# Matmuls whose result nobody reads in TensorE's two pauses of the first tile, and eight gathers spread among GpSimd's multiplications

### What does this kernel compute?

```python
e = jnp.stack([tbl_f[ids[:, f]] for f in range(39)], axis=1)      # 512 x 39 x 16
x0 = xk = e
for idx, (W, b) in enumerate([(w0, b0), (w1, b1), (w2, b2)]):     # 128 outputs each
    z = relu(jnp.einsum('bhd,bkd,hks->bsd', x0, xk, W) + b[None, :, None])
    if idx != 2:
        xk = z[:, :64]; direct.append(z[:, 64:])
    else:
        direct.append(z)
z = jnp.sum(jnp.concatenate(direct, axis=1), axis=-1)
h = jnp.maximum(jnp.concatenate([z, dense_ctx], axis=1) @ W_top1 + b_top1, 0.0)
h = jnp.maximum(h @ W_top2 + b_top2, 0.0)
y = h @ W_top3
```

### Which lines change?

PE waits until tile 0's rows are stored (`x0_stored[0]`), then issues 22 matmuls of 512 columns on the split weights of layer 0, written to the other accumulator, `acc[1]`, which nobody reads before it is started anew; then the contraction of layer 0 of tile 0; then 12 more such matmuls. Ahead of tile 0's turn nothing else changes. In that turn POOL has ten steps (four multiplications of layer 1, one of layer 0 of tile 1, five of layer 2). The ten gathers of the tile three ahead stood eight behind the fifth step, one behind the seventh and one behind the ninth; now there stand three behind the fifth, one behind each of the sixth to ninth, and three behind the tenth.

```diff
-FIRST_GATHERS_AFTER = [(0, 0)] * PL[1] + [(0, 8), (8, 8), (8, 9), (9, 9), (9, GJ), (GJ, GJ)]
+FIRST_GATHERS_AFTER = [(0, 0)] * PL[1] + [(0, 3), (3, 4), (4, 5), (5, 6), (6, 7), (7, GJ)]
...
+FIRST_IDLE, SECOND_IDLE = 22, 12
+assert WIDE * WIDE * LAYER == N and S[0] >= WIDE
...
+            def idle_products(count):
+
+
+                for _ in range(count):
+                    nc.tensor.matmul(acc[1][:, :], w_hi[0][:, 0, 0, :],
+                                     w_hi[0][:, 0:WIDE].rearrange("p i j s -> p (i j s)"), start=True, stop=True)
+
             pe.wait_ge(w_split, 3)
+            pe.wait_ge(x0_stored[0], STORED_INC)
+            idle_products(FIRST_IDLE)
             contract(0, 0, S[0], -S[0], PL[0], -PL[0], 0)
+            idle_products(SECOND_IDLE)
```

### Where does the old version spend its time?

How to read it: one execution, slowest core, us unless ns; L and a number is a source line. 1 busy time by engine, 2 the same in 40 slices (tenths; PEclk the granted TensorE clock), 3 DMA queues, 4 the chain that set the end, 5 groups by cost and what they waited for, 6 DMA issues and landing times.

```text
span 640.4 us, 7593 instructions
## 1 busy us (share of the span) xinstructions
PE 597.6 (93%) x2004; PEld 377.0 (59%) x2004; DVE 552.5 (86%) x498; ACT 348.0 (54%) x433; POOL 518.6 (81%) x340
## 2 busy tenths in 40 slices
PE   0069899999999999999999999999999999999998
PEld 0046566666656666666666666666666666666553
DVE  1379979999999999999999999999999999999550
ACT  3254636565564747466555747465655647465322
POOL 5678999989898998989899998989898956748250
PEclk9989999999999999999999999999999999999999
DMA  9678181644628091735637190825537180902000
GB/s 224 183 265 320 23 316 48 244 131 153 219 72 299 16 337 21 271 101 176 197 108 263 35 337 3 298 74 203 170 141 230 62 307 0 327 17 71 1 0 0
DMA packets 74957, 100.25 MB, mean 157 GB/s; under 512 B 16033, under 2 KB 30369, under 8 KB 74946
## 3 DMA queue, kind: packets, MB, share of 16 engines
q1 hardware_dynamic: 65248, 94.18, 42.8%
q10 hardware_dynamic: 4578, 4.66, 2.7%
q0 software_dynamic: 5120, 1.29, 1.7%
HBM read 94.10 MB, written 6.00 MB: 156 GB/s over the span
## 4 chain that ended last, share of the span: by engine, by line
PE 87%; POOL 8%; issue 2%; DMA 2%; SPq 1%; ACT 0%; POOLq 0%
PE acc L623 38%; PE acc L632 30%; PE acc L637 15%; POOL gathered L313 5%; POOL plain L322 3%; PE split L692 1%; DMA gathered<-tables,rows_now 1%; DMA x_scratch<-gathered 1%; PE split L647 1%; DMA ids_sb<-ids 0%; PE acc L647 0%; SPq L249 0%; PE xk_ps L647 0%; PE split L643 0%; PE xk_ps L697 0%
## 5 line engine op out<-in xcount | busy, mean ns | idle before, releaser
L322 POOL TENSOR_TENSOR plain<-x_pairs,xk_sb 128x1024 f32<-128x1024 f32 x144 | 341.0, 2393 | 44.2 <-ACT xk_sb L428 43.2
L423 ACT CAST prod_hi<-split 128x1024 fp32r<-128x1024 f32 x224 | 223.7, 1014 | 200.8 <-DVE split L536 197.6
L536 DVE TENSOR_TENSOR split<-x_pairs,xk_ps 128x1024 f32<-128x1024 f32 x224 | 273.3, 1227 | 34.6 <-DMA x_pairs<-x_scratch 8.0
L623 PE MATMUL acc<-plain,w_plain 128*128 128x512 f32 x608 | 286.3, 595 | 3.0 <-POOL plain L322 3.0
L545 DVE TENSOR_TENSOR prod_lo<-split,prod_hi 128x1024 fp32r<-128x1024 f32 x224 | 272.3, 1219 | 14.0 <-ACT prod_hi L423 14.0
L632 PE MATMUL acc<-prod_hi,w_lo 128*128 128x512 f32 x448 | 236.4, 528 | 37.6 <-ACT prod_hi L423 37.6
L313 POOL DMA_INDIRECT gathered<-tables,rows_now x160 | 154.0, 962 | 47.1 <-issue 32.7
L632 PE MATMUL acc<-prod_hi,w_hi 128*128 128x512 f32 x448 | 177.1, 395 | 0.0
L623 PEld LDWEIGHTS acc<-plain,w_plain 128*128 128x128 f32 x608 | 115.1, 190 | 93.0 <-issue 76.2
L637 PE MATMUL acc<-prod_lo,w_hi 128*128 128x512 f32 x448 | 140.5, 395 | 0.0
L632 PEld LDWEIGHTS acc<-prod_hi,w_lo 128*128 128x128 f32 x448 | 85.3, 190 | 85.8 <-issue 72.0
(11 more groups left out here) (31 smaller groups left out, 49.0 us busy)
## 6 DMA issues: line engine op xcount, KB each, us to landing
x_pairs<-x_scratch SPq DMA_DIRECT2D x80, 1024.0 KB, 7.2
x_scratch<-gathered SPq DMA_DIRECT2D x64, 72.0 KB
gathered<-tables,rows_now POOLq DMA_INDIRECT x160
x_other<-x_scratch SPq DMA_DIRECT2D x32, 80.0 KB
x_other<-x_scratch SPq DMA_DIRECT2D x16, 96.0 KB
x_scratch<-gathered SPq DMA_DIRECT2D x64, 6.0 KB
wt_sb<-wt ACTq DMA_DIRECT2D x2, 512.0 KB, 4.5
x_scratch<-gathered SPq DMA_DIRECT2D x16, 54.0 KB
```

What stands on the lines that cost most here:

```text
L322: nc.gpsimd.tensor_tensor(plain[:, plain_buffer(g), 0:k, :], x0_pairs[:, parity, c:c + k, :], over_chunks(xk[:, parity, :], k), ALU.mult). ...
L423: nc.scalar.copy(prod_hi[:, buf, 0:k, :], split[:, psum_buffer(g), 0:k, :]).then_inc(hi_ready, 1)
L536: nc.vector.tensor_tensor(split[:, psum_buffer(g), 0:k, :], x0_pairs[:, parity, c:c + k, :], over_chunks(xk_ps[parity][:, :], k), ALU.mult ...
L623: last = nc.tensor.matmul(out, w_plain[layer][:, g, j, :], plain[:, slot, j, :], start=start, stop=False)
```

### How fast was the old version?

| what | value |
|---|---|
| time, median of 3 runs | 642.78 us (642.56 to 644.59) |
| profiled execution: its own time / its span | 642.25 us / 640.4 us |
| busy share of the span | PE 93%, DVE 86%, POOL 81%, ACT 54% |
| chain that ended last, by engine | PE 87%, POOL 8% |
| granted PE clock, 42 to 45, 45 to 48, 48 to 51 us, from 51 us on | 0.77, 0.50, 0.59, 1.00 |
| SP issues the first read of the stored tile 0 | 23.58 us |
| PE's first matmul; end of its first burst; its next matmul | 33.11 us; 40.05 us; 44.54 us |
| spacing of PE's first matmuls, 33.68 to 34.96 us and behind 38.75 us | about 0.43 us and 0.23 us |
| POOL waits for a producer, 100 to 480 us, all together | 3.1 us |

### Faster or slower?

The edit hardly moved the run time (+0.33%).

The changed kernel took 644.98 us (median of 15 runs, 643.15 to 648.47) against 642.90 us for the kernel before, run beside it (15 runs, 642.13 to 644.71). The ratio is 1.0033 with a 95% interval of 1.0021 to 1.0046: slower by 2.1 us, between 1.3 and 3.0 us. The profiled execution of the change took 644.93 us, with a span of 643.1 us.

What follows compares the result with a forecast made beforehand. PE, never idle from about 85 us, sets the pace, but POOL's chain ties with it in tile 1's turn; a 1.7 us POOL wait less 0.3 us saved costs about 1.3: 642.8 + 1.3 = 644.1 us, range 642.3 to 645.3.

Steps and rivals of the forecast that it cites:

- the idle matmuls keep the clock up in layer 1 of tile 0: PE's half clock from 44.5 to 50.7 us goes: about 0.6 us saved in the first contraction, 2 to 3 in layer 1.
- this and the shorter first row of gathers bring PE earlier through tile 0's turn: Layer 2's first multiplication can start at about 65 us instead of 69.39; PE finishes tile 0's turn some 2.4 us earlier.
- `xk_sb` hangs on DVE's pace and comes only 0.6 us earlier: ACT finishes layer 2's input at about 64.8 us instead of 65.44; gathers end at about 63.1, so POOL idles 1.7 us.
- POOL's chain ties with PE's in tile 1's turn: POOL's product, ready at about 108.2 us, is taken by PE at 108.33; with the change at about 109.7 us.
- 0.3 us are saved by spreading the gathers: In POOL's chain, spread gathers cost about 1.16 us against 1.25 in a row, 0.3 us saved.
- the sum: Forecast total for the kernel: 642.8 + 1.3 = 644.1 us.
- all behind it keeps its pace: After tile 1's meeting PE sets the pace, 35.8 us a tile against POOL's 35.3, so the 1.3 to 1.4 us stay.

### Why was the prediction right, and where its size was off?

The forecast was 644.1 us, 1.3 us slower, in a range of 642.3 to 645.3 us; 644.98 us were measured, 2.1 us slower. The forecast gave 0.23 to a loss of more than 0.3% and 0.71 to less; the measured loss was 0.33%, with an interval of 0.21 to 0.46%.

The main cause of the measured 2.1 us: POOL's chain of gathers and multiplications ran without a wait up to the first multiplication of layer 2 in tile 1's turn, where PE took its product as it became ready; the new order of gathers put a wait of 1.68 us into that chain, for `xk_sb`, the input of layer 2 that ACT writes, and PE came 1.61 us later to that point (76.20 us behind POOL's first multiplication instead of 74.59). With the gathers moved and no idle matmuls the distance was 76.6 to 77.2 us in three traces. With the change and two more of the gathers in place of the wait it was 74.61 us, and the time 1.0004 times that of before. With the change and the last three gathers of tile 0's turn left out it was 72.70 us, and the kernel took 640.87 us against 643.07.

- That the idle matmuls keep the clock up in layer 1 of tile 0: right. The granted clock of 0.77, 0.50 and 0.59 between 42 and 51 us became 1.00.
- That this and the shorter first row of gathers bring PE earlier through tile 0's turn, by 2.4 us: right within 0.3 us. Counted from POOL's first multiplication, PE began layer 1 of tile 1 at 83.95 - 33.06 = 50.89 us instead of 86.72 - 33.74 = 52.98 us, 2.1 us earlier.
- That `xk_sb` hangs on DVE's pace and comes only 0.6 us earlier, so that POOL waits 1.7 us for it: right. It came 0.67 us earlier (31.03 us behind POOL's first multiplication instead of 31.70), although PE finished layer 1 some 2.6 us earlier, and the wait was 1.68 us.
- That POOL's chain ties with PE's in tile 1's turn, PE waits there, and arrives later than before: right. The waits were 1.29, 1.02 and 0.71 us.
- That 0.3 us are saved by spreading the gathers: mis-sized. The gathers did get cheaper by 0.31 us in sum (11.72 us instead of 12.03 for the ten and the gaps about them), but a multiplication that stands alone between gathers takes 2.39 us and one of a pair 2.35, a difference that the sum left out: the six from layer 2 of tile 0 to the first of tile 1's turn gave back 0.21 us. So 1.6 us were lost and not 1.3 to 1.4.
- That all behind it keeps its pace: right up to the small MLP at the end (514.74 us against 514.70). The sum had no term for the end: there the profiled execution lost 1.70 us to a half clock that the profiled execution before did not have. The five timed runs of the change with a mean granted clock of 1.000, which can't have it, had a median 1.8 us above before. So of the excess of the median over the sum (2.1 us against 1.3) about 0.3 us are the mis-sized term above; what the rest is isn't shown, and the interval of 1.3 to 3.0 us would also hold the 1.6 us alone.
- Not foreseen at all: that a half clock which is taken away at one place may come back at another. With the idle matmuls and the old order of gathers the kernel took 644.45 us against 643.07, where no loss was expected: the clock fell in PE's pause of 2.86 us ahead of the first plain group of layer 2 and stayed at half until 79 us, and POOL waited 1.15 us for the `xk_sb` of tile 1.

Still open is why the kernel with the gathers moved and no idle matmuls runs in two groups some 3 us apart at the same mean clock (0.995); 11 of its 18 runs took 646.6 to 648.0 us, the others 644.2 to 645.9 us, and all three profiled executions were among the others. In the change, 3 of 15 runs took 647.5 us or more, with a mean clock of 0.992 to 0.995 where the other 12 had 0.995 to 1.000; whether they are the same thing wasn't settled, and without them the median would be 644.88 us. Such times came only where three gathers stand first and three last: no run took over 645.7 us with five gathers first (11 runs) or with the idle matmuls and the old order (11 runs).

### What carries over to other kernels?

Before a pause or a half clock of the busiest engine is mended, follow the next engine's chain through the same stretch: where it runs without a wait and meets the first at one point, a gain ahead of that point is lost there, and a microsecond of wait put into it shows in full. The Trainium skill, page "Perfetto Trace Analysis", section "Identifying the Most-Contended Engine", says to optimize the engine with the highest occupancy first, and to judge TensorE's headroom by other measures than its busy share. By busy share over the whole span that is PE here (93% against POOL's 81%), but what the change cost was decided in the first 110 us, where POOL's chain was the one without a gap. When work is moved out of one engine's row, leave enough of it there to last until the data for the next step arrive: with five gathers there POOL had no wait, with three it waited 1.7 us.

### What did the runs show of the hardware?

PE's clock did not follow the length of a pause alone. Over a pause of 1.78 us that ended at 43.3 us it stayed at full speed in the change; behind a pause of the same length that ended at 45.1 us, and with the same code, it fell some 2 us later in the kernel with idle matmuls and five gathers first (0.81 from 45 to 48 us, 0.62 from 48 to 51). Of the longer pauses, it stayed up over one of 2.59 us (before, at 69 us) and fell in one of 2.86 us (idle matmuls and the old order, at 70 us). The 22 idle matmuls at the start took 6.73 us in the change and 7.94 us with five gathers first, again the same code. By the Trainium skill, page "TensorE: Matmul & The Clock Gate", Part 1, the number of matmuls at the low clock at a kernel's start differs from run to run; the traces agree.

The granted clock of these profiles reads 1.00 at the very start too, from 24 to 27 us in the change and from 33 to 36 us before, although the first matmuls of 512 columns start 0.43 us apart there, as at half clock. At the start the spacing tells the clock.

The two levels, 1.2 and 2.4 GHz, are plain in the spacing of the 512-column matmuls, 0.43 us at the start and 0.23 us later in the kernel before. The same page, section "Wait — 56ns, not 53.3ns?", has 426.7 and 215.7 ns; the trace agrees with the first and shows some 15 ns more for the second, with a weight load for each matmul.

The half clock at the end (1.6 to 1.7 us) came in three of the eight profiled executions, and these three all had idle matmuls and a shorter first row of gathers; PE had been busy without a pause for hundreds of microseconds ahead of it. With one trace of each of them that may be chance.
